# Latent attention in fine steps: two score passes, unnormalised probabilities, moved projections

**Profile.** One profiled execution on the slowest core, in us unless ns is written; L12 is line 12 of the kernel. 1 busy time (PEld: TensorE's weight loads), 2 busy tenths in 40 slices (PEclk: granted clock), 3 DMA queues, 4 the chain that ended last, 5 costly groups with the idle time before them and its releaser, 6 DMA issues. The chain is left out here.

```text
span 2268.6 us, 42214 instructions
## 1 busy us (share of the span) xinstructions
PE 2063.6 (91%) x14854; PEld 1719.7 (76%) x14854; DVE 1709.8 (75%) x5116; ACT 792.7 (35%) x1501; POOL 424.6 (19%) x438
## 2 busy tenths in 40 slices
PE   5666999999999999999999995899989988989987
PEld 4445889889898899889898894666766676767665
DVE  5765888888888888888888884658585868667584
ACT  4432222112221222212221122545454545455453
POOL 3423133212332133311333122000000000000000
PEclk9887999999999999999999997999999999999999
DMA  5550000000000000000000002000000000000000
GB/s 157 177 176 24 1 15 15 15 7 8 15 15 10 5 14 15 15 7 8 14 15 15 2 8 77 8 1 28 0 28 26 1 28 0 28 0 28 0 19 10
DMA packets 51216, 58.54 MB, mean 26 GB/s; under 512 B 4000, under 2 KB 46240, under 8 KB 51104
## 3 DMA queue, kind: packets, MB, share of 16 engines
q1 hardware_dynamic: 48928, 53.23, 7.3%
q10 hardware_dynamic: 2176, 4.19, 0.5%
HBM read 40.64 MB, written 16.78 MB: 25 GB/s over the span
## 5 line engine op out<-in xcount | busy, mean ns | idle before, releaser
L744 PE MATMUL b_bank<-key_up,key_rows 128*128 128x256 f32 x2048 | 451.1, 380 | 0.4 <-DVE key_rows L960 0.4
L744 PEld LDWEIGHTS b_bank<-key_up,key_rows 128*128 128x128 f32 x2048 | 388.5, 190 | 65.2 <-issue 14.4
L56 PE MATMUL b_bank<-b_x_hi,b_key_lo 128*128 128x256 f32 x1024 | 291.4, 285 | 10.1 <-ACT key_rows L810 10.1
L58 PE MATMUL b_bank<-b_x_hi,b_key_hi 128*128 128x256 f32 x1024 | 286.6, 280 | 0.0
L57 PE MATMUL b_bank<-b_x_lo,b_key_hi 128*128 128x256 f32 x1024 | 286.5, 280 | 0.0
L1469 ACT ACTIVATE c_probs<-c_score,c_nmax 128x576 f32<-128x576 f32 x256 | 188.8, 739 | 166.3 <-DVE c_nmax L1581 161.9
L735 PE MATMUL b_bank<-b_weigh_v,b_hot_u 128*128 128x64 f16 x4096 | 234.3, 247 | 0.2 <-DVE key_rows L960 0.2
L735 PEld LDWEIGHTS b_bank<-b_weigh_v,b_hot_u 128*128 128x128 f16 x4096 | 230.1, 124 | 3.3 <-issue 0.3
L960 DVE TENSOR_TENSOR key_rows<-key_rows,b_bank 128x512 f32<-128x512 f32 x256 | 175.5, 687 | 71.4 <-PE b_bank L735 71.2
L805 ACT ACTIVATE b_expo<-b_delta 128x64 f32<-128x64 f32 x32 | 8.2, 256 | 591.5 <-DVE b_coords L888 591.5
L810 ACT ACTIVATE key_rows<-b_bank 128x512 f32<-128x512 f32 x256 | 153.0, 598 | 172.2 <-PE b_bank L58 171.4
(11 more groups left out here) (221 smaller groups left out, 3613.6 us busy)
## 6 DMA issues: line engine op xcount, KB each, us to landing
a_xa<-in_x_dram SPq DMA_DIRECT2D x8, 512.0 KB, 3.5
a_xr<-in_x_dram SPq DMA_DIRECT2D x8, 512.0 KB, 5.1
key_rows<-in_L_ffn_key_in_dram SPq DMA_DIRECT2D x8, 512.0 KB, 4.7
key_up<-in_L_ffn_key_out_dram SPq DMA_DIRECT2D x8, 512.0 KB, 5.7
x_rows<-a_x SPq DMA_DIRECT2D x8, 512.0 KB, 3.6
x_norm_t<-a_xt ACTq DMA_DIRECT2D x8, 512.0 KB, 2.8
b_x_raw<-x_norm_t SPq DMA_DIRECT2D x16, 256.0 KB, 2.7
b_x_rows<-x_rows SPq DMA_DIRECT2D x16, 256.0 KB, 2.8
```

Source lines behind the costliest of these rows:

```text
L56: pe.matmul(out, w_lo, x_hi, start=start, stop=False)
L58: return pe.matmul(out, w_hi, x_hi, start=False, stop=stop)
L744: last = pe.matmul(up_b[t][:, 0:D], gated[:, v, t * P:(t + 1) * P], key_up[:, v, :], start=(v == 0), stop=(v == NV - 1))
```

**Starting point.**

| | before |
|---|---|
| time, median of 3 runs | 2269.82 us (2268.08 to 2270.48) |
| profiled execution: its own time | 2270.35 us |
| profiled execution: span | 2268.6 us |
| TensorE matmul (PE) busy | 2063.6 us, 91% |
| VectorE (DVE) busy | 1709.8 us, 75% |
| ScalarE (ACT) busy | 792.7 us, 35% |
| GpSimd (POOL) busy | 424.6 us, 19% |

**Reference program.**

```python
def _L1_xattn_ref(x, latents, ...):            # x: ctx_1024 (8, 64, 256); latents: (8, 512, 256)
    H, Dh = (8, 64)
    scale = Dh ** (-0.5)
    xn = layer_norm(x, ln_media_w, ln_media_b)
    zn = layer_norm(latents, ln_lat_w, ln_lat_b)
    q = (zn @ Wq).reshape(b, Nz, H, Dh).transpose(0, 2, 1, 3)
    kv_in = jnp.concatenate([xn, zn], axis=1)
    F = kv_in.shape[1]                         # 576
    k = (kv_in @ Wk).reshape(b, F, H, Dh).transpose(0, 2, 1, 3)
    v = (kv_in @ Wv).reshape(b, F, H, Dh).transpose(0, 2, 1, 3)
    sim = jnp.einsum('bhqd,bhfd->bhqf', q * scale, k)
    alphas = jax.nn.softmax(sim, axis=-1)
    out = jnp.einsum('bhqf,bhfd->bhqd', alphas, v)
    return out.transpose(0, 2, 1, 3).reshape(b, Nz, H * Dh) @ Wout
...
x = x + _L1_xattn_ref(ctx_1024, _layernorm(x, axis=-1), ...)
x = x + _L1_ffn_ref(_layernorm(x, axis=-1), L1_ffn_weight)   # one product with a ternary 256x256 matrix
```

**Change tried.** Keys: a head's high part lies on 64 partitions and its low part on the other 64 (`k_parts`), and each query part lies on both halves (`q_parts`, doubled by DMAs within SBUF), so a score half takes two passes: low queries, then high queries, against both key parts. The exponentials are turned and weighted as they are; the reciprocals of the sums of two heads are turned, spread over the 64 rows of each head by small matmuls, and multiplied onto the heads' outputs. After each score tile come one turned chunk and one chunk of values (two matmuls). The value projections of a batch move between the score tiles of its first head; the next batch's query and key projections come between the last turns and values; the sum with the attention and the ternary layer of a batch move into the next one. Rows for the next batch are normalised a tile at a time. Some chunk copies move from VectorE to ScalarE, the scaling of the heads from ScalarE to VectorE.

```diff
+        q_parts = sb("c_q_parts", [P, 2, H, N], F32R)
+        k_parts = sb("c_k_parts", [P, H, F], F32R)
...
+        def turns_at(hh, t):
+            return [(hh - 2, 3), (hh - 2, 4)] if t == 0 and 0 <= hh - 2 < H else [(hh - 1, t - 1)] if t > 0 and 0 <= hh - 1 < H else []
+        def by_scalar(g, fc):
+            return fc in (1, 2, 3) or (fc == 4 and g % 2 == 0)
+        WEIGH = {(2 * c + 2, 3): (c, 0) for c in range(CH)}
+        for fc in (1, 2, 3):
+            WEIGH.update({(2 * c + 3, fc): (c, fc) for c in range(CH - 1)})
+        WEIGH.update({(2 * c + 4, 0): (c, 4) for c in range(CH - 1)})
...
+            def queries_twice(j):
+                for c in range(CH):
+                    sp.wait_ge(proj_dve.sem, proj_dve.at(j, c + 1))
+                    for e, on, other in halves:
+                        sp.dma_start(q_parts[other, :, 2 * c + e, :].bitcast(F32), q_parts[on, :, 2 * c + e, :].bitcast(F32)).then_inc(twice_in[c].sem, 16)
...
             def scores(j, hh, t):
...
                 for half in range(2):
-                    keys = slice(half * F // 2, (half + 1) * F // 2)
-                    last = three_pass(pe, score_v[k % 2][:, half, :], q_hi[e][:, c, cols], q_lo[e][:, c, cols],
-                                      k_hi[:, c, keys], k_lo[:, c, keys], True, True)
+                    o, keys = score_v[k % 2][:, half, :], k_parts[:, hh, half * F // 2:(half + 1) * F // 2]
+                    pe.matmul(o, q_parts[:, LO, hh, cols], keys, start=True, stop=False)
+                    last = pe.matmul(o, q_parts[:, HI, hh, cols], keys, start=False, stop=True)
                 last.then_inc(score_done.sem, 1)
...
+            def turn_inverses(j, c, prev, more):
...
+                pe.transpose(sum_b[1][0:2 * T, 0:P], invs[:, 2 * T * c:2 * T * (c + 1)], ident[:, :]).then_inc(inv_turned.sem, 1)
+            def spread_inverses(j, c):
+                pe.wait_ge(inv_rows_kept.sem, inv_rows_kept.at(j, c + 1))
+                for t in range(T):
+                    last = pe.matmul(sum_b[1][:, t * P:(t + 1) * P], pair_of[:, t, :, :].rearrange("k e d -> k (e d)"), inv_rows[:, :],
+                                     start=True, stop=True)
+                last.then_inc(inv_spread.sem, 1)
...
+            def body(j, prev, more):
...
+                for hh in range(H):
+                    for t in range(T):
+                        scores(j, hh, t)
+                        if hh == 0:
+                            unit(j, 10 + t)
+                        turn_and_weigh(hh, t)
+                        if prev and (hh, t) == (1, 0):
+                            ternary_rows(j - 1)
+                        if prev and hh == 1 and t >= 2:
+                            ternary_product(j - 1, t - 2)
...
+                turn_and_weigh(H, 0)
+                for t in range(1, T):
+                    turn_and_weigh(H, t)
+                    if t == 2:
+                        turn_inverses(j, CH - 1, prev, more)
+                    if more:
+                        unit(j + 1, t + 1)
+                turn_and_weigh(H + 1, 0)
+                spread_inverses(j, CH - 1)
+                if more:
+                    unit(j + 1, 5)
+                weigh_values(j, CH - 1, 1, prev)
...
+                out_product(j)
...
-            def invert(j, k):
-
-                dve.wait_ge(exp_done.sem, exp_done.at(j, k + 1))
-                dve.reciprocal(inv[:, k:k + 1], sums[:, k:k + 1]).then_inc(inv_done.sem, 1)
-                dve.wait_ge(inv_done.sem, inv_done.at(j, k + 1))
-                p = probs[k // T % 2][:, k % T, :]
-                dve.tensor_scalar(p, p, inv[:, k:k + 1], None, ALU.mult).then_inc(norm_done.sem, 1)
...
+            def invert_sums(j, c):
+                dve.wait_ge(exp_done.sem, exp_done.at(j, 2 * T * (c + 1)))
+                dve.reciprocal(invs[:, 2 * T * c:2 * T * (c + 1)], sums[:, 2 * T * c:2 * T * (c + 1)]).then_inc(inv_done.sem, 1)
...
+            def take_heads(j, c):
+                dve.wait_ge(av_done.sem, av_done.at(j, 5 * (c + 1)))
+                dve.wait_ge(inv_kept.sem, inv_kept.at(j, c + 1))
+                dve.tensor_tensor(heads[:, c, :], sum_b[0][:, :], inv_cols[:, :], ALU.mult).then_inc(heads_done.sem, 1)
```

More of the change, by code:

```diff
@@ L1146, in _, with body @@
             sp.wait_ge(s_dve.sem, SETUP_DVE)
[L1147 to L1151, removed]
+            load_z(1)
+            queries_twice(0)
+            def body(j, prev, load, more):
+                if prev:
+                    store(j - 1)
+                rows_through(j)
+                if load:
+                    load_z(j + 2)
+                if more:
+                    queries_twice(j + 1)
+            body(0, False, True, True)
+            with sp.Fori(0, B - 3) as i:
+                body(i + 1, True, True, True)
+            body(B - 2, True, False, True)
+            body(B - 1, True, False, False)
             store(B - 1)
@@ L1237, in turn_rows, with unit @@
                 last.then_inc(proj_done.sem, 1)
-            def project(j, first, last_one):
-                if first == 2:
+            def unit(j, u):
+                if u == 2:
                     pe.wait_ge(exp_done.sem, exp_done.at(j, 0))
                     pe.wait_ge(zlo_done.sem, zlo_done.at(j, 1))
[L1245 to L1262, removed]
@@ new lines, in unit @@
+                if 6 <= u < 10:
+                    pe.wait_ge(proj_dve.sem, proj_dve.at(j, u - 4 - 2 + 1))
+                if 10 <= u < 12:
+                    copied, count = ev_at(j, -1, 3 + u - 10)
+                    pe.wait_ge(copied.sem, count)
+                if u >= 12:
+                    pe.wait_ge(proj_act.sem, proj_act.at(j, u - 2 + 1))
+                o = unit_bank(u)
+                for d in range(C):
+                    if u < 10:
+                        name, c = ("wq", u - 2) if u < 6 else ("wk", u - 6)
+                        cols = slice(c * P, (c + 1) * P)
+                        last = three_pass(pe, o[:, :], w_hi[name][:, d, cols], w_lo[name][:, d, cols],
+                                          z_hi[:, d, :], z_lo[:, d, :], d == 0, d == C - 1)
+                    else:
+                        cols = slice((u - 10) * P, (u - 9) * P)
+                        last = three_pass(pe, o[:, :], z_hi[:, d, cols], z_lo[:, d, cols],
+                                          w_hi["wv"][:, d, :], w_lo["wv"][:, d, :], d == 0, d == C - 1)
@@ L1264, in scores @@
+                last.then_inc(proj_done.sem, 1)
             def scores(j, hh, t):
                 k = T * hh + t
-                if k >= 2:
+                if k == 0:
+                    pe.wait_ge(kctx_done.sem, kctx_done.at(j, 1))
+                if k < 2:
+                    pe.wait_ge(proj_dve.sem, proj_dve.at(j, 6 + 2 * k))
+                else:
                     pe.wait_ge(exp_done.sem, exp_done.at(j, k + 1 - 2))
-                c, e = hh // 2, hh % 2
                 cols = slice(t * P, (t + 1) * P)
+                if t == 0 and hh % 2 == 0:
+                    pe.wait_ge(twice_in[hh // 2].sem, twice_in[hh // 2].at(j, 32))
@@ L1291, in turn_probs @@
                 for t in range(T):
-                    last = pe.transpose(turn_bank(n)[0:w, t * P:(t + 1) * P], probs[hh % 2][:, t, fc * P:fc * P + w], ident[:, :])
+                    last = pe.transpose(turn_b[n % 2][0:w, t * P:(t + 1) * P], probs[g % 2][:, t, fc * P:fc * P + w], ident[:, :])
                 last.then_inc(turned.sem, 1)
[L1295 to L1299, removed]
-                    pe.wait_ge(vctx_done.sem, vctx_done.at(j, 1))
[L1301 to L1308, removed]
-                last.then_inc(av_done.sem, 1)
@@ L1330, in out_product, with weigh_values @@
-            def out_product(j, more):
+            def weigh_values(j, c, fc, prev):
+                for e in range(2):
+                    copied, count = ev_at(j, 2 * c + e, fc)
+                    pe.wait_ge(copied.sem, count)
+                if fc == 0:
+                    if c > 0:
+                        pe.wait_ge(heads_done.sem, heads_done.at(j, c))
+                    else:
+                        pe.wait_ge(proj_act.sem, proj_act.at(j, 14))
+                        if prev:
+                            pe.wait_ge(y_done.sem, y_done.at(j - 1, 1))
+                if c == 0 and fc == T:
+                    pe.wait_ge(vctx_done.sem, vctx_done.at(j, 1))
+                if fc == T:
+                    pe.sem_inc(passed.sem, 1)
+                for e in range(2):
+                    cols = slice((2 * c + e) * DH, (2 * c + e + 1) * DH)
+                    v = v_rows[:, fc, cols] if fc < T else v_ctx[:, cols]
+                    w = P if fc < T else S
+                    last = pe.matmul(sum_b[0][DH * e:DH * e + DH, :], v, probs_t[e][0:w, fc, :],
+                                     start=(fc == 0), stop=(fc == T))
+                last.then_inc(av_done.sem, 1)
@@ new lines, in turn_inverses @@
+            def turn_inverses(j, c, prev, more):
```

(260 more changed lines are left out.)

304 lines of the change are left out of this document (119 added, 185 removed).

**Forecast.** The prediction took TensorE to hold the last stage, busy 90.4 of 100 us; 5 us less work plus 6 us less idle make 11 us per batch, 88 us over eight, giving 2182 us, between 2140 and 2225 us.

**Outcome.** Change in run time: -2.3%.

The changed kernel takes 2216.87 us (median of 4 runs, 2215.01 to 2217.78), the kernel before 2269.98 us in the same comparison: a ratio of 0.9766, 95% interval 0.975 to 0.9783, or 53 us less.

What follows compares the result with a forecast made beforehand.

Steps and rivals of the forecast that it cites:

- A score pass less is worth 8.3 us of TensorE per batch: Last stage, TensorE: dropping one of three passes per score half, 64 matmuls per batch starting 0.13 us apart, saves 8.3 us.
- TensorE's net is 5 us less: Last stage, per batch: TensorE loses 8.3 us of score pass and gains 3 us of small matmuls for inverses, net -5 us.
- TensorE's pauses fall from 10 to 4 us per batch: Last stage: TensorE's idle of about 10 us per batch falls to about 4 us, with turns and values between score tiles.
- tiles without values waiting for ScalarE: Score tiles: ScalarE needs 1.33 us per tile, TensorE about 1 us, so tiles without a values step wait for ScalarE.
- The scaling was not the bound, but in between: VectorE's reciprocal and scaling, 21.6 us per batch: not the bound, but between the maxima and ahead of the turns.
- The fine order could tie a tile into one series: Score, maximum, exponential and copy in series, 2.6 us per tile: batch 110 us, kernel near 2300 us; chance of slower 0.05.
- The doubled queries stay hidden: Doubling the queries by DMA has some 20 us of lead and should stay hidden.

**Why the prediction was right in direction and too large.**

The main cause of the 53 us is that TensorE pauses less: 5.6 instead of 10.0 us per batch of about 100, which is 4.4 of the 6.0 us that a batch gained. The pauses fell because small values steps between the score tiles keep ScalarE supplied, and because VectorE's scaling left the way. With the values weighed in one go again, and all else of the change kept, the kernel took 2278.0 us, 61 us more than the changed kernel's 2216.9 and slower than the kernel before; the scaling put back into the changed kernel cost 42 us, the third score pass 46 us.

- "A score pass less is worth 8.3 us of TensorE per batch": right; the scores went from 29.2 to 20.5 us. That alone is not time: with nothing but the pass left out of the kernel before, it gave 17 us, not 66, since TensorE's pauses grew by 3.8 us per batch while its work fell by 6.3. The forecast counted the 8.3 us in full, and in the new order about two thirds of that held (46 us when put back).
- "TensorE's net is 5 us less": this is the step that failed by its size. It was 1.6 us. The inverses (reciprocals of the softmax sums, turned and spread by small matmuls) took 4.6 us per batch instead of the 3 assumed, near the 4.7 us that the prediction had given as the most; with three of four spreading matmuls left out the kernel took 2196.8 us, 20 us less, so the 2.6 us per batch that TensorE then worked less came back nearly in full. The values took 1.8 us more in single steps, and the projections 0.6 us more; neither stood in the sum.
- "TensorE's pauses fall from 10 to 4 us per batch": they did fall, but 5.6 us stayed, and mostly not for the reason given. The forecast named tiles without values waiting for ScalarE. That is only 1.7 us of it; most of the rest are waits for VectorE at single places: a row tile normalised just before it is turned (1.8 us), the low part of the ternary rows (1.2 us), the reciprocals (0.7 us).
- "The scaling was not the bound, but in between": right. VectorE was busy 60 of 98 us without it and 75 of 103 with it put back, never near full, and 42 us of time went with it. TensorE's pauses were 8.8 instead of 5.6 us per batch then, some 25 us over eight; an estimated 15 us came by TensorE's clock, which fell after the longer pauses and which the forecast did not consider. Left out of the kernel before, with nothing else changed, the scaling gave 21 us.
- "The fine order could tie a tile into one series", the way to a slower kernel, did not come; the opposite did: the order with values in one go is the one that starves ScalarE, which then stood for 5.4 us at a time.
- "The doubled queries stay hidden": right; they land in 3.6 us, about 22 us pass from the first issue to the first scores of the batch, and no wait of TensorE names a DMA.

The sum was 11 us per batch, 5 of work and 6 of pauses; measured were 1.6 and 4.4, 6.0 together, 47 of the 53 us over eight batches. (The batch before the change lasts 104.0 us from store to store, not the 106 read off the count of tiles.)

The Trainium skill, page "Perfetto Trace Analysis", section "Optimization Strategy", says of stretches with different limits that "performance may be improved by interleaving those regimes". This case's runs agree: with the values in one go TensorE works through them for 4.6 us at a time and ScalarE runs out of scores, while the score tiles load ScalarE too; taking the interleaving back cost 61 us.

The parts don't add up: alone in the old order, two passes gave 17 us and no scaling 21 us; taken out of the new order, each of the three parts (two passes, no scaling, values in small steps) cost 42 to 61 us of the 53 gained. The fine order alone on three passes and with the scaling was not run, so its worth by itself stays open. So does that of the moved projections, the moved ternary layer and the chunk copies given to ScalarE.

**What to carry to other kernels.**

When one engine feeds two others, a long run of work that only it can do can leave them idle, and in this kernel they did not catch up afterwards: cut such a run into pieces and put them between the steps that feed. Removed work pays only in an order that can use it, so look first at what the engine will wait for once it is faster. Cost the small matmuls of a replacement at their spacing in the trace, not by their size, and count them in the sum at the bound until a run shows less. Look for what makes the pauses of the bound engine longer, too: here longer pauses also brought its clock down.

**What the runs showed of the hardware.**

TensorE's granted clock fell within a batch where its pauses came close together. With the values in one go, TensorE stood for most of the first stretch below, and in the 2 us after it the granted clock was 0.50, 1.2 of 2.4 GHz (windows view, the clock is the number before the DMA share):

```profile
1800.00:1803.40 3.40, 1.13 (x8) 0.93 (x8) 2.04 (x5) 2.54 (x7) 0.00 (x0) 0.99 0.00 0
1803.40:1805.40 2.00, 1.99 (x9) 1.97 (x10) 1.25 (x3) 1.15 (x3) 0.00 (x0) 0.50 0.00 0
```

```profile
1804.57 0.44 PE L1325 MATMUL c_score<-c_k_parts,c_q_parts 128*128 128x288 f32 x1
1804.81 0.44 PE L1324 MATMUL c_score<-c_k_parts,c_q_parts 128*128 128x288 f32 x1
1805.05 0.44 PE L1325 MATMUL c_score<-c_k_parts,c_q_parts 128*128 128x288 f32 x1
```

The same score passes that start 0.13 us apart elsewhere start 0.24 us apart here. So the pauses can cost a second time, and how much differs by kernel. In the batches shown of the kernel before and of the changed kernel the clock stayed at 1.00; the changed kernel had one fall in its loop, after a pause of 1.8 us, and that batch lasts 99.7 us where the others last 98.0. With the scaling put back the clock fell after a pause of 2.6 to 2.7 us in each of the seven batches that have it; a batch with one fall lasts 102.8 to 103.0 us and one with two 104.6, about 1.7 us for a fall. With the values in one go a batch with two falls lasts only some 0.6 us longer than one with one (106.1 against 105.4 to 105.7), and with one score pass left out of the kernel before a fall cost at most 0.7 us (101.3 to 102.0 us with one, 101.3 with none). The Trainium skill, page "TensorE: Matmul & The Clock Gate", Part 1, "What's actually happening", puts it so: "the default state is throttled, and activity releases the throttle"; the trace agrees, with 0.50 after the pauses and 1.00 again later in the same batch.

A matmul over only 8 rows and 128 columns is not a small one: each spreading matmul stands in the trace as two records of 283 ns, and each record costs 131 to 135 ns from start to start, as much as a score pass of 128 rows and 288 columns. One spreading matmul thus costs TensorE two such score passes.
